# Epsilons folded into the variance aggregation, negated queries, and a new order of every engine's list, in a cross-attention and mixture-of-experts kernel

### What does this kernel compute?

```python
def norm0(x):                                   # no gain, no shift
    return (x - mean(x)) / sqrt(var(x) + 1e-5)

q = norm0(x); k = v = ctx
scale = q[:, ::64].reshape(b, -1)               # one factor per key
x = x + softmax((q @ k.T) * scale[:, None, :]) @ v
r = x                                           # the layer around the layer
z = norm0(x)
n1 = layer_norm(z, g1, be1)                     # eps 1e-5 a second time
y = z + n1 + (n1 @ mix_w + mix_b)
n2 = layer_norm(y, g2, be2)
combine = top2_weights(softmax(n2 @ router_w))
h = silu(einsum('td,edf->tef', n2, w1) + b1)
y = y + einsum('te,ted->td', combine, einsum('tef,efd->ted', h, w2) + b2)
x = r + y
```

### What does the change do?

The instructions that added epsilon to a variance are gone. The statistics of a tile get one more group of three numbers (count 0, mean 0, and 128 times epsilon as the group's sum of squares), so that the aggregation itself gives variance plus epsilon. For the doubled normalisation two aggregations are made, of 9 and of 12 numbers, in place of one aggregation of 6 and a multiply-add. The factor 1 + epsilon goes into a constant of the mixing weights. The queries are made with a negative sign, and the negated 1/sigma is no longer made. Casts of weight parts and copies out of PSUM move between ScalarE and VectorE, the PSUM banks are dealt anew, one warm-up product at the start and one before the early chunks are dropped, and the lists of all engines are in a new order.

```diff
@@ -13,6 +13,7 @@
 P = 128
 EPS = 1e-5
+EPS_OF_DOUBLED = EPS * EPS / (1.0 + EPS)
 TOP_K = 2
...
@@ -336,20 +334,20 @@
             pool.wait_ge(var_rows_ready, 1)
-            nc.gpsimd.tensor_tensor(rstd0[:, rows], var0[:, rows], minus_half[:, 0:1], ALU.pow).then_inc(rstd_rows_ready, 1)
+            nc.gpsimd.tensor_tensor(rstd0[:, rows], meanvar[:, rows, 1], minus_half[:, 0:1], ALU.pow).then_inc(rstd_rows_ready, 1)
             def x_rstd(b):
-                pool.wait_ge(var0_ready[b], 1)
-                nc.gpsimd.tensor_tensor(rstd0[:, pair(b)], var0[:, pair(b)], minus_half[:, 0:TB],
+                pool.wait_ge(var0_ready[b], TB)
+                nc.gpsimd.tensor_tensor(rstd0[:, pair(b)], meanvar[:, pair(b), 1], minus_half[:, 0:TB],
                                         ALU.pow).then_inc(rstd0_ready[b], 1)
             def rstd1_of(i):
                 pool.wait_ge(*made(var1_made, i))
-                nc.gpsimd.tensor_tensor(rstd1[:, i], var1[:, i], minus_half[:, 0:2], ALU.pow).then_inc(rstd1_by_pool, 1)
+                nc.gpsimd.tensor_tensor(rstd1[:, i], moments1[:, i, :, 1], minus_half[:, 0:2], ALU.pow).then_inc(rstd1_by_pool, 1)
             def rstd2_of(i):
                 pool.wait_ge(*made(var2_made, i))
-                nc.gpsimd.tensor_tensor(rstd2[:, i:i + 1], var2[:, i:i + 1], minus_half[:, 0:1],
+                nc.gpsimd.tensor_tensor(rstd2[:, i:i + 1], meanvar[:, second + i, 1:2], minus_half[:, 0:1],
                                         ALU.pow).then_inc(rstd2_by_pool, 1)
             def scale_key(b, j):
@@ -384,10 +382,10 @@
                 pool.wait_ge(*made(x1s_made, i))
                 nc.gpsimd.tensor_tensor(resid[:, i], x1s[:, i], x2[:, i], ALU.add).then_inc(resid_ready, 1)
-            scale_key(0, 1)
+            scale_key(0, 2)
             mix_and_one()
+            x_rstd(1)
             x_rstd(0)
-            x_rstd(1)
             first_low(0)
             first_low(1)
             rstd1_of(1)
...
@@ -474,6 +472,10 @@
                 act.wait_ge(const_tp, 1)
                 nc.scalar.copy(const_cols[:], const_ps[:, 0:ROWS]).then_inc(const_ready, 1)
+            def spread_be1():
+                act.wait_ge(const_ready, 1)
+                nc.scalar.activation(be1_wide[:], ident[:], ACT.Identity, bias=const_cols[:, BE1], scale=0.0).then_inc(be1_ready, 1)
             def softmax(i):
                 act.wait_ge(*made(expbias_made, i))
                 nc.scalar.activation(probs[:, i], probs[:, i], ACT.Exp, bias=expbias[:, i:i + 1],
@@ -485,7 +487,8 @@
             def mix_weights():
                 act.wait_ge(prep_mm, 1)
-                nc.scalar.copy(mixwc[:], prep_ps[:, 0:D]).then_inc(mixwc_ready, 1)
+                nc.scalar.activation(mixwc[:], prep_ps[:, 0:D], ACT.Copy, scale=(1.0 + EPS) ** -0.5).then_inc(mixwc_ready, 1)
             def load_silu():
                 nc.scalar.activation(warm[:], warm[:], ACT.Silu)
@@ -528,64 +531,64 @@
             scale_turned()
             scale_key(0, 0)
-            scale_key(0, 2)
-            scale_key(1, 1)
-            keys_turned(0)
+            scale_key(0, 3)
             query_turned(1)
             scale_key(1, 0)
-            scale_key(1, 3)
+            keys_turned(0)
+            scale_key(1, 1)
             constants_turned()
+            query_turned(3)
             keys_turned(1)
+            query_turned(2)
             softmax(1)
-            first_high(0)
             softmax(0)
-            probs_turned(1, 0)
-            second_high(0)
+            probs_turned(1, 1)
             probs_turned(0, 0)
             probs_turned(0, 1)
             softmax(3)
+            spread_be1()
             softmax(2)
+            mix_weights()
             be1_through_mix()
-            mix_weights()
-            probs_turned(3, 0)
+            x1_turned(1)
             probs_turned(3, 1)
+            x1_turned(0)
             probs_turned(2, 0)
-            x1_turned(0)
+            first_high(3)
             probs_turned(2, 1)
             load_silu()
             x1_turned(3)
+            second_high(2)
+            x1_turned(2)
...
@@ -624,17 +627,17 @@
             step(nc.vector.memset(wanted[:], 1.0))
             step(nc.vector.memset(meanvar[:], 1.0))
             nc.vector.memset(minus_half[:], -0.5).then_inc(minus_half_set, 1)
-            step(nc.vector.memset(var_scale[:, 0:1], 1.0 + EPS))
-            step(nc.vector.memset(var_scale[:, 1:2], 1.0))
-            step(nc.vector.memset(var_shift[:, 0:1], EPS * EPS))
-            step(nc.vector.memset(var_shift[:, 1:2], EPS))
+            step(nc.vector.memset(stats[:, :, 6:8], 0.0))
+            step(nc.vector.memset(stats[:, :, 8:9], D * EPS))
+            step(nc.vector.memset(stats1[:, :, 6:12], 0.0))
+            settle()
+            step(nc.vector.memset(stats1[:, :, 8:9], D * EPS_OF_DOUBLED))
+            step(nc.vector.memset(stats1[:, :, 11:12], D * (EPS - EPS_OF_DOUBLED)))
             dve.wait_ge(xrows_in, 16)
-            step(nc.vector.bn_stats(stats[0:QR, T], xrows[:]))
+            step(nc.vector.bn_stats(stats[0:QR, T, 0:6], xrows[:]))
             settle()
-            step(nc.vector.bn_aggr(meanvar[0:QR, T], stats[0:QR, T]))
-            settle()
-            nc.vector.tensor_scalar(var0[:, rows], meanvar[:, rows, 1], EPS, None, ALU.add).then_inc(var_rows_ready, 1)
+            nc.vector.bn_aggr(meanvar[0:QR, T], stats[0:QR, T]).then_inc(var_rows_ready, 1)
             dve.wait_ge(rstd_rows_ready, 1)
             nc.vector.tensor_scalar(qrows[:], xrows[:], meanvar[0:QR, T, 0:1], rstd0[0:QR, rows], ALU.subtract,
                                     ALU.mult).then_inc(qrows_ready, 1)
@@ -651,21 +654,18 @@
             def x_stats(i):
                 dve.wait_ge(x_in[i // TB], 16)
-                named(("stats", i), nc.vector.bn_stats(stats[:, i], xs[:, i]))
+                named(("stats", i), nc.vector.bn_stats(stats[:, i, 0:6], xs[:, i]))
             def x_aggregate(b):
                 for i in range(b * TB, (b + 1) * TB):
                     wait_step(("stats", i))
-                    named(("mean", i), nc.vector.bn_aggr(meanvar[:, i], stats[:, i]))
-            def x_variances(b):
-                for i in range(b * TB, (b + 1) * TB):
-                    wait_step(("mean", i))
-                nc.vector.tensor_scalar(var0[:, pair(b)], meanvar[:, pair(b), 1], EPS, None, ALU.add).then_inc(var0_ready[b], 1)
+                    nc.vector.bn_aggr(meanvar[:, i], stats[:, i]).then_inc(var0_ready[b], 1)
             def make_query(i):
-                wait_step(("mean", i))
-                nc.vector.tensor_scalar(qn[:, i], xs[:, i], meanvar[:, i, 0:1], None, ALU.subtract).then_inc(qn_by_dve, 1)
+                dve.wait_ge(var0_ready[i // TB], i % TB + 1)
+                nc.vector.tensor_scalar(qn[:, i], xs[:, i], meanvar[:, i, 0:1], -1.0, ALU.subtract,
+                                        ALU.mult).then_inc(qn_by_dve, 1)
             def scale_key(b, j):
                 dve.wait_ge(scale_ready, 1)
@@ -681,31 +681,18 @@
                 dve.wait_ge(*made(pT_tp_made, (i, half)))
                 nc.vector.tensor_copy(pT[:, i, half * 256:(half + 1) * 256], pT_ps[i][half][:, 0:256]).then_inc(pT_by_dve, 1)
-            def x1_turned(i):
-                dve.wait_ge(*made(x1T_tp_made, i))
-                nc.vector.tensor_copy(x1T[:, i], x1T_ps[i][:, 0:P]).then_inc(x1T_by_dve, 1)
             def scale_mix():
                 dve.wait_ge(const_ready, 1)
                 dve.wait_ge(mixw1_ready, 1)
                 nc.vector.tensor_scalar(mixwg[:], mixw1[:], const_cols[:, G1], None, ALU.mult).then_inc(mixwg_ready, 1)
-            def spread_be1():
-                dve.wait_ge(const_ready, 1)
-                nc.vector.tensor_scalar(be1_wide[:], ident[:], 0.0, const_cols[:, BE1], ALU.mult, ALU.add).then_inc(be1_ready, 1)
             def row_max(i):
                 dve.wait_ge(*made(score_made, i))
-                wait_step(("minus_rstd", i // TB))
-                nc.vector.tensor_scalar(probs[:, i], score_ps[i][:], minus_rstd0[:, i:i + 1], None, ALU.mult, ALU.min,
+                dve.wait_ge(rstd0_ready[i // TB], 1)
+                nc.vector.tensor_scalar(probs[:, i], score_ps[i][:], rstd0[:, i:i + 1], None, ALU.mult, ALU.min,
                                         accum_out=expbias[:, i:i + 1]).then_inc(expbias_by_dve, 1)
-            def negated_rstd(b):
-                dve.wait_ge(rstd0_ready[b], 1)
-                named(("minus_rstd", b), nc.vector.tensor_scalar(minus_rstd0[:, pair(b)], rstd0[:, pair(b)], -1.0, None,
-                                                                 ALU.mult))
             def recip_sum(i):
                 dve.wait_ge(*made(prob_made, i))
@@ -719,16 +706,12 @@
             def x1_stats(i):
                 dve.wait_ge(*made(x1_made, i))
-                named(("stats1", i), nc.vector.bn_stats(stats[:, i], x1[:, i]))
```

(207 more changed lines are left out.)

33 lines of the change are left out of this document (12 added, 21 removed).

### What did one profiled run look like?

The page is one execution under the profiler, slowest core; times in us unless marked ns, Lnnn a source line. Parts: engine busy times, 40 slices in busy tenths (PEclk is TensorE's granted clock), DMA queues, the critical chain, the costliest instruction groups (busy, mean ns, idle before and its releaser), DMA issues.

```text
span 72.1 us, 1243 instructions
## 1 busy us (share of the span) xinstructions
PE 67.8 (94%) x355; PEld 52.8 (73%) x355; DVE 53.7 (74%) x172; ACT 51.6 (72%) x107; POOL 38.7 (54%) x47
## 2 busy tenths in 40 slices
PE   5999999999689999999999999999999999999960
PEld 2257457899259997876788878878877877879950
DVE  1388789699997559999994678999994396704580
ACT  3447598988585799999997699998788878430000
POOL 5433615792844299479998690009959115680000
PEclk9999999999999999999999999999999999999999
DMA  0874699999960000000006998000000000000013
GB/s 2 239 210 147 150 290 331 320 329 339 339 197 17 0 0 0 0 0 0 0 18 180 281 217 314 27 5 0 0 0 0 0 0 0 0 9 5 0 36 110
DMA packets 9267, 7.41 MB, mean 103 GB/s; under 512 B 728, under 2 KB 7340, under 8 KB 9260
## 3 DMA queue, kind: packets, MB, share of 16 engines
q1 hardware_dynamic: 8444, 6.93, 32.7%
q10 hardware_dynamic: 816, 0.39, 1.8%
HBM read 7.04 MB, written 0.28 MB: 102 GB/s over the span
## 4 chain that ended last, share of the span: by engine, by line
PE 68%; SPq 7%; DMA 7%; DVE 7%; ACT 4%; issue 2%; POOL 1%
PE bank L1092 18%; PE bank L1096 18%; PE bank L1093 18%; DMA w2s<-in_L_ffn_w_dram 7%; PE bank L1135 5%; PE bank L1079 2%; PE bank L1002 2%; PE bank L1085 2%; PE bank L1080 2%; SPq L292 1%; DVE x L717 1%; SPq L287 1%; SPq L295 1%; DVE stats L722 1%; ACT probs L479 1%
## 5 line engine op out<-in xcount | busy, mean ns | idle before, releaser
L841 DVE TENSOR_TENSOR hidl<-bank,hidh 128x512 fp32r<-128x512 f32 x28 | 18.9, 685 | 5.3 <-ACT hidh L527 5.1
L520 ACT ACTIVATE bank<-bank,const_cols 128x512 f32<-128x512 f32 x28 | 19.3, 700 | 3.3 <-PE bank L1096 2.8
L527 ACT CAST hidh<-bank 128x512 fp32r<-128x512 f32 x27 | 16.8, 636 | 0.0
L367 POOL TENSOR_TENSOR w1l<-w1s,w1h 128x512 fp32r<-128x512 f32 x8 | 10.5, 1310 | 5.3 <-DVE w1h L616 3.2
L428 POOL TENSOR_TENSOR pT<-pT 128x512 f32<-128x512 f32 x5 | 6.5, 1305 | 11.0 <-DVE pT L852 10.8
L1092 PE MATMUL bank<-hidh,w2h 128*128 128x512 f32 x28 | 11.2, 401 | 0.0
L1096 PE MATMUL bank<-hidl,w2h 128*128 128x512 f32 x28 | 11.2, 399 | 0.0
L1093 PE MATMUL bank<-hidh,w2l 128*128 128x512 f32 x28 | 11.2, 398 | 0.0
L1096 PE MATMUL bank<-n2l,w1h 128*128 128x512 f32 x27 | 10.7, 397 | 0.0
L1093 PE MATMUL bank<-n2h,w1l 128*128 128x512 f32 x27 | 10.7, 396 | 0.0
L1092 PE MATMUL bank<-n2h,w1h 128*128 128x512 f32 x27 | 10.7, 396 | 0.0
(11 more groups left out here) (136 smaller groups left out, 125.1 us busy)
## 6 DMA issues: line engine op xcount, KB each, us to landing
w1s<-in_L_ffn_w_dram SPq DMA_DIRECT2D x8, 256.0 KB, 5.5
w2s<-in_L_ffn_w_dram SPq DMA_DIRECT2D x8, 256.0 KB, 5.6
weight_all<-weight_rows SPq DMA_DIRECT2D x7, 256.0 KB, 5.3
kv<-in_ctx_dram ACTq DMA_DIRECT2D x1, 256.0 KB, 3.0
xs<-in_x_dram SPq DMA_DIRECT2D x2, 128.0 KB, 3.1
kv<-in_ctx_dram SPq DMA_DIRECT2D x1, 256.0 KB, 3.6
out_dram<-result SPq DMA_DIRECT2D x2, 64.0 KB, 1.5
out_dram<-result ACTq DMA_DIRECT2D x2, 64.0 KB, 1.6
```

What stands on the lines that cost most here:

```text
L367: nc.gpsimd.tensor_tensor(w1l[:, e], w1s[:, e], w1h[:, e].bitcast(F32), ALU.subtract).then_inc(w1l_ready, 1)
L520: nc.scalar.activation(activated(n), chunk_ps(n)[:], ACT.Silu, bias=const_cols[:, n:n + 1]).then_inc(hid_ready, 1)
L527: nc.scalar.copy(hidh[:, n % H_BUFS], activated(n)).then_inc(hidh_ready, 1)
L841: nc.vector.tensor_tensor(hidl[:, n % H_BUFS], activated(n), hidh[:, n % H_BUFS].bitcast(F32), ALU.subtract).then_inc(hidl_ready, 1)
```

### How fast was the old version?

| | |
|---|---|
| median of 3 runs | 73.69 us (73.66 to 73.85) |
| profiled execution | 73.86 us, its span 72.1 us |
| TensorE busy | 67.8 us, 94% |
| VectorE, ScalarE, GpSimd busy | 53.7, 51.6, 38.7 us |
| chain that ended last | PE 68%, SP queue 7%, DMA 7%, DVE 7%, ACT 4%, POOL 1% |

### Faster or slower?

Faster: a run takes 0.67% less time than it did.

The changed kernel took 73.28 us (median), the kernel before 73.71 us beside it. The ratio is 0.9933, with a 95% interval of 0.9917 to 0.9948, so the change makes the kernel 0.7% faster. Ratios are taken over the undisturbed executions, medians over all of them. The profiled execution has a span of 71.4 us, against 72.1 us before.

The account below looks back on a forecast made before the run. Bound: VectorE's list up to the u2 turning at 23.13 us. Out: 0.85, 0.2 (x1T copy), 0.2 us (shifts); back: 0.5 (aggregations), 0.35 us (probabilities copy); zero before 13 us. 73.69 - 0.4 = 73.3 us, range 72.8 to 73.9.

Parts of the forecast that it names:

- What VectorE saves moves the whole rest forward: Up to the turning of the last u2, savings on VectorE bring everything behind them forward, 0.4 us in sum.
- 0.85 us out and 0.5 us back: VectorE from 13 us on: four multiply-adds and four additions removed, about 0.85 us; four more aggregations added, about 0.5 us.
- VectorE's list is nearly gapless: VectorE up to the turning at 23.13 us: almost no idle time, so its savings count; no size of its own.
- The last gate is the turning of the last tiles' u2 at 23.13 us: Normalised rows of both batch entries reaching TensorE set the end; this turning is last and comes 0.4 us earlier.
- The size at the gate: At the turning of the last u2: 0.4 us earlier, and as much at the kernel's end.
- The zero ahead of 13 us: Before 13 us: a 0.7 us 1/sigma put first, against two casts off ScalarE and no negations; counted as zero.
- The rival: First tiles delayed by 0.7 + 0.4 us less the savings, TensorE idling before the turning: 74.1 us; slower given 0.19.
- TensorE's dense work is left alone, so nothing is to be had there: TensorE from 26.7 to 66.0 us, busy for all 39.3 us at clock 1.00: unchanged, no gain.

### Why was the prediction right, and where its sum was not?

The forecast was 0.4 us off 73.69 us, that is 73.3 us; the kernel took 73.28 us, 0.43 us less than before beside it (0.55 us in a second measurement). The total is right. Its terms are partly wrong, and they made up for each other, which is luck.

**The main cause of the gain.** It is the folded epsilons. Put alone into the kernel before, with its old lists, they gave 73.17 us against 74.02 us on the same chip, as much as the whole change. In the trace 0.45 us of it is the shorter way to the experts' first full product, and 0.25 us a quicker pace of the products, which comes with the fold but through moved tiles. Taken out of the changed kernel, they left it slower than before: 74.9 us against 73.82 us, though a part of that is owed to where the instructions were put back. The new lists add nothing on top that device time shows: on the chip where the fold alone took 73.17 us, the changed kernel with only its first two 1/sigmas swapped back took 73.32 us. Within the new lists single places do count. With one swap undone in VectorE's list, the u2 of tile 0 (its normalised rows, the input of the early chunks) back behind the x2 of tile 3 (the input of that tile's second normalisation), the stretch from VectorE's first attention result to the first expert product over all tokens took 13.00 us in place of 12.68 us, and the kernel 73.73 us in place of 73.32 us (73.56 us without its four slowest executions).

**"What VectorE saves moves the whole rest forward."** The prediction took the removed multiply-adds and additions as slots and summed them. For the fold alone its terms are 0.85 us out and 0.5 us back, 0.35 us net. This step held: the fold alone moved the first full expert product 0.45 us forward, counted from where the old list hangs. Counted from VectorE's first attention result the same stretch is 13.41 us, against 13.53 and 13.38 us in two profiles of the kernel before, and the fold seems to save nothing. That is the wrong starting point, as the next paragraph shows.

**"VectorE's list is nearly gapless."** This step missed a wait. The chain that ended last in the kernel before does not come from VectorE but from a DMA: the first expert's w2 lands, ScalarE casts it, and the softmaxes of tiles 3 and 2 stand behind that cast (start us, us, what):

```profile
6.57 5.09 DMA w2s<-in_L_ffn_w_dram
11.68 0.62 ACT w2h L471
12.30 0.55 ACT pT L459 x2
12.85 0.72 ACT probs L479 x2
14.34 0.36 DVE x L717
```

In three profiles of the old list without the fold (the kernel before twice, and once with its tiles moved) the first full expert product starts 14.85, 14.86 and 14.86 us behind the start of this cast, while the first attention result wanders by 0.37 us. The change moves the cast to VectorE, where it runs at 22.54 us, and the chains of the changed kernel no longer pass through it. The prediction counted the casts that ScalarE is rid of among the things that balance ahead of 13 us, and put the sum of them at zero. What this move alone is worth was not tried. An estimate comes from the kernel before with six warm-up products, where TensorE is late and the landing doesn't hold the chain: its stretch from the first attention result is 13.20 us, so the landing would add 0.2 to 0.3 us to the 13.53 and 13.38 us. For the same reason the 0.77 us by which the stretch of the changed kernel (12.68 us in both its profiles) is shorter is not all owed to VectorE's list.

**"The last gate is the turning of the last tiles' u2 at 23.13 us."** This step failed. TensorE is busy without a pause from the first early chunk on, which needs the first two tiles only: 44.32 of 44.36 us before, 44.07 of 44.22 us after, up to the last expert. So what sets the end is the start of that chunk, which came at 21.26 and 21.39 us before and at 20.77 and 20.64 us after; the turning at 23.13 us falls in a stretch in which TensorE has other work. The rows of this gate in the kernel before (start us, us, what):

```profile
20.64 0.57 ACT n2h L505
21.26 0.39 PE bank L1079
```

**The size at the gate.** The prediction had 0.4 us; the first early chunk came 0.62 us earlier on average. Missing from the sum was the order itself. The swap of u2 and x2 stands in the diff, and in the timeline of the kernel before the two start 0.26 us apart on VectorE (19.63 and 19.89 us); undoing it delayed the chunk by 0.31 us behind the first attention result. The second aggregation was also taken at about 0.12 us a tile and took a slot of 0.09 us.

**The zero ahead of 13 us.** The prediction said that the later 1/sigma of the first tiles would be balanced by the savings there. The first attention result comes at 13.27 and 13.14 us, before at 13.00 and 13.28 us, so zero was right. With the two 1/sigmas in the old order the first row maximum started only 0.16 us earlier, then waited for the scores, and the time was 73.32 us. The rival, in which this swap and a cast moved between the first row maxima delay the first tiles and give 74.1 us, did not occur.

**"TensorE's dense work is left alone, so nothing is to be had there."** The net is near that: 39.04 us against 39.10 us. It hides two terms that the prediction did not have. The products follow each other at 232.5 ns instead of 234.2 ns, over 165 products about 0.3 us less (165 x 1.7 ns). And the new order of the expert products has a stall of 0.31 us that the old one has at 0.15 us, at the first product that waits for VectorE's low part of its own chunk, and two smaller ones behind it. TensorE's timeline in the changed kernel:

```profile
31.76 0.39 PE L1059 MATMUL bank<-hidh,w2l 128*128 128x512 f32 x1
31.99 0.40 PE L1062 MATMUL bank<-hidl,w2h 128*128 128x512 f32 x1
32.53 0.47 PE L1058 MATMUL bank<-hidh,w2h 128*128 128x512 f32 x1
```

The start of the third product is 0.54 us behind the second, where 0.23 us is the rule. With the fold alone, and so the old order, the stage took 38.85 us: the new order gives back about 0.2 us here.

**Where the pace comes from.** The kernel before, with an unused tile of 192 bytes ahead of the statistics and no other change, ran these products at 232.3 ns and the stage in 38.83 us instead of 39.1 us. The fold changes the sizes of the statistics tiles and so moves the tiles behind them too, and its products have the same pace (232.4 ns, 38.85 us) as those of that kernel. That the fold's pace is owed to its moved tiles is inferred from this agreement; the changed kernel with its fold taken out has the quick pace as well (232.5 ns), so the folded instructions are not what makes it. The device time with the unused tile, 73.56 us against 73.73 us with a ratio of 0.9991 (0.9964 to 1.0019), doesn't settle what it is worth. The Trainium skill, "SBUF — State Buffer", section "Operand start alignment", asks that an operand start at a multiple of its element size, 4 bytes for fp32, and calls this a matter of legality and not of speed; every kernel here obeys it, and the two paces differ all the same.

**What stays open.** The fold alone took 0.85 us less than before on its chip, as the median. Its profile accounts for 0.45 us behind the landing and 0.25 us of pace, less 0.06 to 0.18 us for a later landing: 0.5 to 0.7 us. How much of the device time the pace is worth is open, and so is the part of the negated queries and of the moved cast. The earlier first attention result of the fold alone (12.85 us against 13.00 and 13.28 us) is not needed for this account; it may come from its scale rows, 0.16 us earlier, or from TensorE's full clock, whose first record in that profile begins at 3.69 us against 5.64 us before. In the changed kernel the chain that ended last runs through ScalarE between 14.56 and 20.15 us, with 1.28 us for loading the silu function's table at 16.83 us, so a further saving on VectorE alone need not move the end.

### What carries over to other kernels?

Before a saving is measured as a stretch between two points, ask whether the chain that ended last passes the first of them: from VectorE's first attention result the fold alone seemed to save nothing, from the DMA landing on which the chain hung it saved 0.45 us. The gate is the point behind which TensorE has no pause any more, not the last turning in the chain. Look in a reordered list for the one item that feeds that gate: one swap held 0.31 us here. And before a small gain is credited to an instruction, try the old kernel with its tiles moved, since that alone changed the mean spacing of the products by 0.8%.

### What did the hardware show that was not expected?

- The mean pace of 128x512 products with no waits was 234.2 ns or 232.3 to 232.5 ns, depending on where tiles lie in SBUF. The Trainium skill, "TensorE: Matmul & The Clock Gate", section "Wait — 56ns, not 53.3ns?", has 215.7 ns from start to start for 512 columns at 2.4 GHz. Both paces measured here lie above it, at a granted clock of 1.00, that is the level of 2.4 GHz; the measurement decides for this kernel.
- At the start TensorE's products ran at half pace, and the column of the granted clock doesn't show it: two score products of 512 columns took 1.66 us in place of 1.02 us under a reading of 1.00. The column reads 1.00 wherever the trace holds no clock record. The first record of the full clock (the level of 2.4 GHz) begins at 3.54 us in the changed kernel, at 5.64 us in the kernel before, at 8.56 us there with six warm-up products, and at 9.35 us in the changed kernel without the fold, and the products are slow ahead of these points and quick behind them. Other profiles, the second of the changed kernel among them, have no record at all.
- The idle time ahead of the scale rows doesn't tell by itself when the half pace ends. It was 0.59 us in the two profiles in which the half pace lasted longest and 0.15 us in the kernel before, but 0.98 us in the changed kernel without the fold and with seven warm-up products, where the products had full pace from 5.0 us on.
- One program differs here from execution to execution. In one profile of the changed kernel the six idle products behind the scale rows took 0.53 us, in the other 0.82 us:

```profile
4.00 0.53 PE L964 MATMUL bank<-const-bfloat16-1.0 128*128 128x128 bf16 x6
```

```profile
4.04 0.82 PE L964 MATMUL bank<-const-bfloat16-1.0 128*128 128x128 bf16 x6
```

  The Trainium skill, "TensorE: Matmul & The Clock Gate", section "What's actually happening", says that the number of slow products at a kernel's start varies between runs of the same kernel. The two profiles agree with that.
- Adding an empty group to an aggregation is nearly free: an aggregation of 12 numbers took 0.17 us, one of 9 numbers 0.18 to 0.20 us, one of 6 numbers 0.17 to 0.18 us.
